# Expert products of a layer tower: the order of TensorE's passes within a group, and the split of PSUM's banks

### What does this kernel compute?

```python
x = _layernorm(hidden_states, ln_gamma, ln_beta)
tokens = x.reshape(-1, D)                        # D = 192
probs = jax.nn.softmax(tokens @ router_w, axis=-1)
topw, topi = jax.lax.top_k(probs, 2)
gates = ...                                      # topw / sum(topw), set at topi
h = jax.nn.silu(jnp.einsum('td,edf->etf', tokens, w1))   # w1: 8 x 192 x 768
y = jnp.einsum('etf,efd->etd', h, w2)                    # w2: 8 x 768 x 192
out = residual + jnp.einsum('te,etd->td', gates, y)
```

### Which lines change?

The first layer's PSUM tile grows from four banks to six, one for each output block. The tiles for turned rows and for the output shrink from two banks to one. TensorE now runs the six full passes of a group one after the other, and then the six 64-row passes. The waits follow the new buffers: a full pass waits until silu has read its bank in the group before, turning waits until the rows of the group before are copied, and the second layer until the output of the group before is copied.

```diff
--- before.py
+++ after.py
@@ -2470,9 +2470,9 @@
         xT = pt.sb("xT", [P, 2, 2, GROUP_ROWS])
         hid = pt.sb("hid", [P, 2, M, GROUP_ROWS])
         y = pt.sb("y", [P, 2, SK, D])
-        hid_ps = pt.ps("hid_ps", [P, 4, 2, GROUP_ROWS])
-        turned_ps = pt.ps("turned_ps", [P, 2, 2, GROUP_ROWS])
-        out_ps = pt.ps("out_ps", [P, 2, SEQ])
+        hid_ps = pt.ps("hid_ps", [P, M, 2, GROUP_ROWS])
+        turned_ps = pt.ps("turned_ps", [P, 2, GROUP_ROWS])
+        out_ps = pt.ps("out_ps", [P, SEQ])
         w1_in = [pt.sem("w1_in_even"), pt.sem("w1_in_odd")]
         w2_in = [pt.sem("w2_in_even"), pt.sem("w2_in_odd")]
         gathered = [pt.sem(f"gathered{n}") for n in range(4)]
@@ -2565,11 +2565,11 @@
                 def turn_x(g, j, turn):
                     pe.wait_ge(gathered[j], turn * (16 * SK) + 16 * SK)
                     pe.wait_ge(doubled, g + 1)
-                    if not (isinstance(g, int) and g < 2):
-                        pe.wait_ge(turned_copied, g - 1)
+                    if not (isinstance(g, int) and g == 0):
+                        pe.wait_ge(turned_copied, g)
                     for n in range(2):
                         for k in range(SK):
-                            last = pe.transpose(turned_ps[:, j % 2, n, P * k:P * k + P], x[:, j, k, P * n:P * n + P], idn[:, :])
+                            last = pe.transpose(turned_ps[:, n, P * k:P * k + P], x[:, j, k, P * n:P * n + P], idn[:, :])
                     last.then_inc(turned_done, 1)
 
                 def first(g, j, pair):
@@ -2577,26 +2577,22 @@
                     c = j % 2
                     pe.wait_ge(w1_in[c], pair * 48 + 48)
                     pe.wait_ge(turned_copied, g + 1)
-                    for p in range(HALVES):
-                        at = (j * HALVES + p) % 2
-                        if not (isinstance(g, int) and g * HALVES + p < 2):
-                            pe.wait_ge(func_done, g * HALVES + (p - 1))
-                        for odd in range(2):
-                            m = 2 * p + odd
-                            pe.matmul(hid_ps[:, 2 * at + odd, 0, :], w1_sb[:, c, P * m:P * m + P], xT[:, c, 0, :], start=True, stop=False)
-                        for odd in range(2):
-                            half = slice(REST * odd, REST * odd + REST)
-                            pe.matmul(hid_ps[:, 2 * at + odd, 0, :], w1_rest[half, c, p, :], xT[half, c, 1, :],
-                                      start=False, stop=True).then_inc(hid_done, 1)
+                    for m in range(M):
+                        if m % 2 == 0 and not (isinstance(g, int) and g == 0):
+                            pe.wait_ge(func_done, g * HALVES + (m // 2 - HALVES + 1))
+                        pe.matmul(hid_ps[:, m, 0, :], w1_sb[:, c, P * m:P * m + P], xT[:, c, 0, :], start=True, stop=False)
+                    for m in range(M):
+                        half = slice(REST * (m % 2), REST * (m % 2) + REST)
+                        pe.matmul(hid_ps[:, m, 0, :], w1_rest[half, c, m // 2, :], xT[half, c, 1, :], start=False, stop=True).then_inc(hid_done, 1)
 
                 def second(g, c, pair):
                     pe.wait_ge(w2_in[c], pair * 16 + 16)
                     pe.wait_ge(func_done, g * HALVES + HALVES)
-                    if not (isinstance(g, int) and g < 2):
-                        pe.wait_ge(out_copied, g - 1)
+                    if not (isinstance(g, int) and g == 0):
+                        pe.wait_ge(out_copied, g)
                     for k in range(SK):
                         for m in range(M):
-                            last = pe.matmul(out_ps[:, c, D * k:D * k + D], hid[:, c, m, P * k:P * k + P],
+                            last = pe.matmul(out_ps[:, D * k:D * k + D], hid[:, c, m, P * k:P * k + P],
                                              w2_sb[:, c, m, :], start=(m == 0), stop=(m == M - 1))
                     last.then_inc(out_done, 1)
 
@@ -2625,8 +2621,7 @@
                         act.wait_ge(out_done, g - 1)
                     for p in range(HALVES):
                         act.wait_ge(hid_done, g * M + (2 * p + 2))
-                        at = 2 * ((j * HALVES + p) % 2)
-                        act.activation(hid[:, c, 2 * p:2 * p + 2, :], hid_ps[:, at:at + 2, 0, :], ACT.Silu).then_inc(func_done, 1)
+                        act.activation(hid[:, c, 2 * p:2 * p + 2, :], hid_ps[:, 2 * p:2 * p + 2, 0, :], ACT.Silu).then_inc(func_done, 1)
 
                 def double(g, j, turn):
 
@@ -2655,7 +2650,7 @@
                         dve.wait_ge(hid_done, g * M - M)
                     dve.sem_inc(scaling, 1)
                     for n in range(2):
-                        last = dve.tensor_scalar(xT[:, c, n, :], turned_ps[:, c, n, :], affine[:, n, 0:1], affine[:, n, 1:2],
+                        last = dve.tensor_scalar(xT[:, c, n, :], turned_ps[:, n, :], affine[:, n, 0:1], affine[:, n, 1:2],
                                                  ALU.mult, ALU.add)
                     last.then_inc(turned_copied, 1)
 
@@ -2663,7 +2658,7 @@
                     dve.wait_ge(out_done, g + 1)
                     if not isinstance(pair, int) or pair:
                         dve.wait_ge(stored[c], pair * (16 * SK))
-                    dve.tensor_copy(y[:, c, :, :].rearrange("p k d -> p (k d)"), out_ps[:, c, 0:SK * D]).then_inc(out_copied, 1)
+                    dve.tensor_copy(y[:, c, :, :].rearrange("p k d -> p (k d)"), out_ps[:, 0:SK * D]).then_inc(out_copied, 1)
 
                 dve.wait_ge(affine_in, 16 * 6)
                 scale(0, 0)
```

### Where does the old version spend its time?

How to read it: one execution, slowest core, us unless ns; L and a number is a source line. 1 busy time by engine, 2 the same in 40 slices (tenths; PEclk the granted TensorE clock), 3 DMA queues, 4 the chain that set the end, 5 groups by cost and what they waited for, 6 DMA issues and landing times. The chain is left out here.

```text
span 4887.2 us, 75424 instructions
## 1 busy us (share of the span) xinstructions
PE 4069.6 (83%) x21066; PEld 2084.3 (43%) x21066; DVE 2877.0 (59%) x5216; ACT 2142.8 (44%) x4504; POOL 1086.9 (22%) x1330
## 2 busy tenths in 40 slices
PE   4669999996699999876888879799999547999992
PEld 3323333342223333342366646444444325777772
DVE  3978888747888888445244423177777766111114
ACT  2536666624366666442266612166565320222220
POOL 6730000005500000011022200022222211444440
PEclk8879999998799999995599989899999868999996
DMA  6642222203622222000011110154444111555556
GB/s 86 181 123 78 77 78 78 61 0 113 179 62 78 78 78 78 9 5 2 2 26 26 26 36 0 29 103 83 86 83 83 35 42 53 171 168 168 167 168 189
DMA packets 464504, 389.55 MB, mean 80 GB/s; under 512 B 67454, under 2 KB 420913, under 8 KB 464369
## 3 DMA queue, kind: packets, MB, share of 16 engines
q1 hardware_dynamic: 439024, 346.98, 26.8%
q0 software_dynamic: 16896, 34.63, 3.2%
q10 hardware_dynamic: 8448, 6.29, 0.4%
HBM read 282.70 MB, written 103.83 MB: 79 GB/s over the span
## 5 line engine op out<-in xcount | busy, mean ns | idle before, releaser
L798 DVE TENSOR_REDUCE att_neg_max<-att_s_ps 128x1 f32<-128x512 f32 x1536 | 994.8, 685 | 197.6 <-PE att_s_ps L612 190.5
L740 ACT ACTIVATE att_probs<-att_st_ps 128x1024 f32<-128x1024 f32 x768 | 749.8, 1016 | 406.6 <-PE att_st_ps L675 406.5
L612 PE MATMUL att_s_ps<-main_H 96*128 96x512 bf16 x1536 | 556.3, 395 | 100.7 <-DVE att_neg_max L798 62.4
L675 PE MATMUL att_st_ps<-main_H 99*128 99x512 bf16 x1536 | 460.4, 382 | 13.3 <-issue 6.5
L656 PE MATMUL att_o_ps<-att_probs,att_v_sb 128*32 128x512 f32 x3072 | 410.8, 607 | 1.4 <-ACT att_probs L740 1.4
L612 PEld LDWEIGHTS att_s_ps<-main_H 96*128 96x128 bf16 x1536 | 132.9, 97 | 614.0 <-DVE att_neg_max L798 509.8
L2599 PE MATMUL slots_out_ps<-slots_w,slots_hid 128*128 128x192 f32 x1728 | 292.7, 326 | 0.0
L2658 DVE TENSOR_SCALAR slots_xT<-slots_turned_ps,slots_affine 128x256 f32<-128x256 f32 x144 | 71.7, 539 | 374.9 <-PE slots_turned_ps L2572 374.9
L773 POOL CAST att_max_parts<-att_neg_max 128x16 bf16<-128x16 f32 x96 | 18.8, 196 | 1216.2 <-DVE att_neg_max L798 1216.2
L2599 PEld LDWEIGHTS slots_out_ps<-slots_w,slots_hid 128*128 128x128 f32 x1728 | 279.1, 190 | 0.3 <-issue 0.3
L915 PE MATMUL dense_out_ps<-dense_staged,tok_wf 128*128 128x512 f32 x576 | 251.4, 599 | 16.0 <-ACT dense_staged L902 16.0
(11 more groups left out here) (319 smaller groups left out, 7173.4 us busy)
## 6 DMA issues: line engine op xcount, KB each, us to landing
slots_w<-in_L_ffn_w_dram SPq DMA_DIRECT2D x72, 576.0 KB, 4.2
main_H<-q_parts SPq DMA_DIRECT2D x576, 64.0 KB, 2.2
main_H<-k_parts SPq DMA_DIRECT2D x576, 64.0 KB, 2.2
sets_v_rep<-v_rows SPq DMA_DIRECT2D x256, 128.0 KB, 4.9
slots_w<-in_L_ffn_w_dram SPq DMA_DIRECT2D x72, 384.0 KB, 4.1
v_rows<-proj_v_sb SPq DMA_DIRECT2D x96, 256.0 KB, 3.2
att_v_sb<-v_rows SPq DMA_DIRECT2D x96, 256.0 KB, 2.8
q_parts<-main_H SPq DMA_DIRECT2D x96, 192.0 KB, 2.3
```

Source lines behind the costliest of these rows:

```text
L612: pe.matmul(s_ps[:, m % 2, :], q_sb[0:96, s, h, P * q:P * q + P], k_sb[0:96, s, h, :], start=True, stop=True).then_inc(s_done, 1)
L675: last = pe.matmul(st_ps[:, h, :], k_sb[0:ROWS, s, h, P * t:P * t + P], q_sb[0:ROWS, s, h, :], start=True, stop=True)
L740: act.activation(probs[:, t % 2, 2 * half:2 * half + 2, :], st_ps[:, 2 * half:2 * half + 2, :], ACT.Exp, scale=SCALE).then_inc(exp_done, 1)
L798: dve.tensor_reduce(neg_max[:, s % 2, h, q:q + 1], s_ps[:, m % 2, :], AX.X, ALU.max, negate=True).then_inc(s_read, 1)
```

### How fast was the old version?

| | |
|---|---|
| time, median of 3 runs | 4899.47 us (4895.44 to 4900.32) |
| profiled execution, its own time | 4889.2 us |
| its span | 4887.2 us |
| TensorE busy over the span | 4069.6 us (83%) |
| VectorE busy | 2877.0 us (59%) |
| ScalarE busy | 2142.8 us (44%) |
| GpSimd busy | 1086.9 us (22%) |
| mean granted TensorE clock | 0.908 |

### What was predicted before the run?

TensorE was taken to bound the expert stage; four changes of row count fewer, at 0.20 us each in 72 groups, give 57 us, from 4899.5 to 4842 us, range 4830 to 4872.

### Faster or slower?

The kernel now needs 1.2% less time.

| | before | after |
|---|---|---|
| time, median | 4898.49 us (4 runs) | 4838.15 us (4 runs, 4833.15 to 4840.21) |
| ratio, 95% interval | | 0.9879 (0.9865 to 0.9894) |
| span of the profiled execution | 4887.2 us | 4831.2 us |
| TensorE busy over the span | 4069.6 us | 4010.3 us |
| one group of the expert products | 9.37 us | 8.57 us |

The kernel became 60.3 us faster (52 to 66 us by the interval). The median of before is of four runs here; one was added beside the new kernel's.

A forecast was written before the change was run, and what follows sets the result against it.

The forecast's parts named there:

- TensorE is the bound in the expert stage: Expert stage: TensorE busy all 60.00 us of the stretch read, at a granted clock of 1.00, so 2.4 GHz.
- Each change of row count costs 0.20 us: Expert first layer: each change between 128 and 64 rows costs 0.20 us; six such boundaries per group become two.
- About 0.1 us draining and 0.1 us of exposed load: Expert first layer: the claimed split of the 0.20 us that each change between 128 and 64 rows costs.
- The 64-row pairs keep overlapping when three follow each other: Expert first layer: consecutive 64-row pairs overlap, four records taking two steps, 0.43 us, without a boundary's 0.20 us.
- The rival that each pair keeps its 0.63 us: Expert first layer: consecutive 64-row pairs don't overlap, only full passes gain, 29 us, giving 4871 us; no chance of its own.
- Banks and waits cost nothing: Expert stage: nothing else on the path; output copy keeps over 2.5 us of room, rows turned and silu similar.
- The way to slower: Expert second layer: one output bank, copy held up by scatter, wait 1.1 us a group, 4920 us; slower given 0.03.

### Why was the prediction right?

The kernel became 60.3 us faster, 4898.49 to 4838.15 us. The main cause is that TensorE changes between 128-row and 64-row passes twice in each of the 72 groups instead of six times, and each of the four changes that are gone cost it 0.20 us. A group of the expert products went from 9.37 to 8.57 us, and 0.80 x 72 = 57.6 us. The rest of the 60.3 us lies within the spread of the runs.

- **TensorE is the bound in the expert stage.** Right. It is busy throughout, before and after, at the same granted clock of 1.00, and the stage became 58.4 us shorter, 683.0 to 624.6 us. The forecast 4842 us, 3.9 us from the median, came from this stage alone.
- **Each change of row count costs 0.20 us, by comparing four full records (each f32 matmul leaves two records in the trace) in 1.06 us with 0.87 us by their columns.** Right for the changes that the new order takes out, and shown with six, four, two and no changes in a group. With only the order of before put back into the changed kernel, a group took 9.37 us and the kernel was level with before (ratio 1.0002, 0.9993 to 1.0012): six changes. With the blocks in runs of four and two, four changes, a group took 8.98 us and the kernel 25.8 us less. With two changes a group takes 8.57 us. With the 64-row passes turned into 128-row passes, which gives another result but leaves no change of row count, the order of before and the order of the change took 9.52 us a group alike, 4901.75 and 4901.88 us. For the two changes that stay, the uniform 0.20 us is a little high: they cost 0.34 us together. The forecast's sum doesn't use them. In all these kernels the 64-row passes are also the ones that run two at a time, so whether the row count or the pairing sets the price isn't told apart.
- **About 0.1 us draining and 0.1 us of exposed load.** The starts of the records agree: at a boundary two successive steps take 0.31 and 0.32 us instead of 0.22, and the first weight loads begin with their matmuls, where they begin 0.21 us ahead between passes of the same row count. This split is read from the trace. No run took away one half alone, so it isn't shown as the sum is, and that the first half is draining is argued from the gap alone.
- **The 64-row pairs keep overlapping when three follow each other.** Right: twelve records take 1.50 us, six steps of 0.217 and 0.2 for the boundary. The rival that each pair keeps its 0.63 us, for 4871 us, would have needed 1.90 us.
- **Banks and waits cost nothing.** Right but for 0.7 us. The one output bank makes TensorE wait once, for 0.7 us, between the last two groups, where no first layer lies between two second layers. The kernel with the new banks and the old order has the same wait. The forecast hadn't named it. Turned rows and silu made TensorE wait nowhere after the stage's start. The way to slower, a copy held up by the scatter, didn't occur: the copy begins 0.20 us after the second layer's last step and takes 0.56 us, and TensorE comes back for the bank 3.9 us after its end.

The Trainium skill, TensorEngine Tiling (Array Packing), section Key Properties, says that changing the tiling mode, not just the tile, drains TensorE. By that rule, the trace agrees: the passes over the lower and the upper 64 rows follow each other in steps of 0.22 us, and only the change between 64 and 128 rows costs time. Here the changes taken out cost 0.20 us each, of which draining looks like half.

### What carries over to other kernels?

Where passes of different row counts alternate on a TensorE that is never idle, count the changes and sort the passes by row count; the price is read by comparing the start-to-start time of a short run with its columns at the rate of a long uniform run, since TensorE's busy share says 100% in both. Halved passes that run two at a time are worth little if each pair pays two changes: before, they saved 0.15 us a group against plain 128-row passes (9.37 against 9.52 us), and in one run they save 0.95 us. Spend PSUM banks where they permit such an order, and take them from tiles whose reader is done long before the next write.

### What did the runs show of the hardware?

The change from 64-row passes to the turning was cheaper than the others, about 0.15 us: the last 64-row step is stretched by 0.1 us, but the turning, which starts its loads with its matmuls there, takes 0.49 us against 0.44 us behind 128-row passes. So two changes cost a group 0.34 us (8.57 us against 18 steps of 0.216, 0.44 for the turning and 3.90 for the second layer, 8.23 us), and each two more cost 0.39 to 0.41 us. The weight loads of 128-row f32 passes, 0.19 us each, were hidden behind running matmuls of the same rows: the step was 0.1625 us for 192 columns and 0.216 us for 256, the same 0.84 ns a column, with nothing left for the load.

The price doesn't grow with the columns. The dense feed-forward stage of the same kernel, which the change leaves alone, alternates in the same way with passes of 512 columns. Its rows in the changed kernel's trace, at a granted clock of 1.00:

```profile
2906.35 7.97 PE L1665 MATMUL dense_ffn_out_ps<-dense_ffn_w,dense_ffn_hid 128*128 128x192 f32 x48
2914.15 1.88 PE L1654 MATMUL dense_ffn_hid_ps<-dense_ffn_xT,dense_ffn_w 128*128 128x512 f32 x4
2915.96 1.13 PE L1657 MATMUL dense_ffn_hid_ps<-dense_ffn_xT,dense_ffn_w_rest 64*128 64x512 f32 x4
2917.02 1.98 PE L1654 MATMUL dense_ffn_hid_ps<-dense_ffn_xT,dense_ffn_w 128*128 128x512 f32 x4
2918.93 1.13 PE L1657 MATMUL dense_ffn_hid_ps<-dense_ffn_xT,dense_ffn_w_rest 64*128 64x512 f32 x4
```

The 48 records of 192 columns take 7.80 us, 0.1625 us each, so one of 512 columns should take 0.433 us. Four full records take 1.91 us (2917.02 to 2918.93) against 1.73 us by their columns, and four 64-row records 1.06 us (2915.96 to 2917.02) against 0.87 us in two steps. Each change thus costs 0.18 to 0.19 us with passes of twice the columns. No run reorders that stage.

The Trainium skill, TensorE: Matmul & The Clock Gate, Part 3, says in its list of what overlaps that a weight load overlaps running matmuls only where its row group differs; the text above that list also lets a load for the background weight buffer go ahead. By these rows the list's sentence doesn't hold for the f32 passes here: the loads begin 0.21 us ahead of their matmuls while passes over the same 128 rows still run. The measurement decides.
